# Vision tower kernel: a reordered opening, and attention values computed on token tiles and placed by transfers

**Profile.** The page is one execution under the profiler, slowest core; times in us unless marked ns, Lnnn a source line. Parts: engine busy times, 40 slices in busy tenths (PEclk is TensorE's granted clock), DMA queues, the critical chain, the costliest instruction groups (busy, mean ns, idle before and its releaser), DMA issues. The chain is left out here.

```text
span 628.8 us, 11650 instructions
## 1 busy us (share of the span) xinstructions
PE 563.8 (90%) x4471; PEld 420.5 (67%) x4471; DVE 356.8 (57%) x965; ACT 225.8 (36%) x536; POOL 177.3 (28%) x229
## 2 busy tenths in 40 slices
PE   3199899999999999999999999999999989999390
PEld 2175577776777788767667778767777767778140
DVE  2126576675467754784487664864577656435430
ACT  2112455323166532231384523231665232270040
POOL 5005564322335203203254121123352120100103
PEclk9999979999999999999999999999999999999696
DMA  9590130000100010040100100101740008822100
GB/s 236 95 304 1 39 77 3 1 1 1 40 2 2 2 39 1 2 115 1 40 1 3 40 1 0 42 0 40 257 147 2 2 0 291 292 71 94 58 3 7
DMA packets 23354, 36.95 MB, mean 59 GB/s; under 512 B 2726, under 2 KB 18824, under 8 KB 23295
## 3 DMA queue, kind: packets, MB, share of 16 engines
q1 hardware_dynamic: 20546, 34.19, 17.6%
q10 hardware_dynamic: 1774, 1.49, 0.8%
q0 software_dynamic: 976, 0.47, 0.6%
HBM read 30.99 MB, written 5.59 MB: 58 GB/s over the span
## 5 line engine op out<-in xcount | busy, mean ns | idle before, releaser
L851 PE MATMUL ps<-a2T,glu_area 128*128 128x296 f32 x352 | 89.3, 414 | 2.8 <-ACT a2T L1033 2.8
L851 PEld LDWEIGHTS ps<-a2T,glu_area 128*128 128x128 f32 x352 | 66.3, 190 | 23.1 <-issue 3.1
L874 PE MATMUL ps<-a2T,gate_area 128*128 128x296 f32 x256 | 72.3, 421 | 2.1 <-ACT a2T L1030 1.9
L884 PE MATMUL ps<-gate_area,hid 128*128 128x256 f32 (+1 forms) x320 | 73.3, 383 | 0.0
L1242 POOL TENSOR_TENSOR mix<-mix,share 128x592 f32<-128x592 f32 x32 | 40.2, 1255 | 102.3 <-DVE share L1446 102.3
L884 PEld LDWEIGHTS ps<-gate_area,hid 128*128 128x128 f32 (+1 forms) x320 | 57.0, 182 | 11.4
L874 PEld LDWEIGHTS ps<-a2T,gate_area 128*128 128x128 f32 x256 | 45.6, 190 | 17.0 <-issue 5.7
L744 PE MATMUL ps<-front,hid 128*128 128x256 f32 (+1 forms) x240 | 55.8, 389 | 0.7 <-issue 0.7
L863 PE MATMUL ps<-glu_area,hid 128*128 128x256 f32 (+1 forms) x240 | 54.4, 379 | 0.0
L744 PEld LDWEIGHTS ps<-front,hid 128*128 128x128 f32 (+1 forms) x240 | 44.0, 186 | 11.0 <-issue 2.5
L863 PEld LDWEIGHTS ps<-glu_area,hid 128*128 128x128 f32 (+1 forms) x240 | 43.2, 182 | 11.6 <-issue 4.5
(11 more groups left out here) (186 smaller groups left out, 893.9 us busy)
## 6 DMA issues: line engine op xcount, KB each, us to landing
front<-in_x SPq DMA_DIRECT2D x11, 576.0 KB, 5.7
mix<-in_L_ffn_exp_wo SPq DMA_DIRECT2D x7, 512.0 KB, 11.1
front<-in_L_ffn_exp_wi SPq DMA_DIRECT2D x3, 1024.0 KB, 8.8
front<-in_L_ffn_exp_wo SPq DMA_DIRECT2D x6, 512.0 KB, 10.2
mix<-in_L_ffn_exp_wi SPq DMA_DIRECT2D x3, 1024.0 KB, 10.4
glu_area<-in_L_ffn_exp_wi SPq DMA_DIRECT2D x2, 1024.0 KB, 7.0
glu_area<-in_L_attn_w SPq DMA_DIRECT2D x3, 640.0 KB, 7.1
token_rows<-y SPq DMA_DIRECT2D x3, 528.0 KB, 3.0
```

What stands on the lines that cost most here:

```text
L851: mm = pe.matmul(bank(kind, g, i)[:, 0:HALF], w[:, k, :], a2T[:, k, n * HALF:(n + 1) * HALF], start=(k == 0), stop=(k == DM - 1))
L874: mm = pe.matmul(bank("gate", g, i)[:, 0:HALF], gwi_s[:, k, f * P:(f + 1) * P], yT[:, k, n * HALF:(n + 1) * HALF], start=(k == 0), stop=(k ...
L884: mm = pe.matmul(bank("logit", g, t)[0:n, 0:D], hidT[:, f, a:a + n], gwo_s[:, f, :], start=(f == 0), stop=(f == FT - 1))
```

**Starting point.**

| what | value |
|---|---|
| time, median of 3 runs | 632.5 us (631.21 to 634.28) |
| the profiled execution: its own time, its span | 630.75 us, 628.8 us |
| granted TensorE clock, mean of the span | 0.978 |
| TensorE products busy | 563.8 us (90%) |
| VectorE busy | 356.8 us (57%) |
| ScalarE busy | 225.8 us (36%) |
| GpSimd busy | 177.3 us (28%) |

**Reference program.**

```python
h = concat([cls, patches @ W.T + b]) + pos_enc           # 64 x 37 x 256
x = layernorm(h); a = layernorm(x) * ln1_g + ln1_b
q, k, v = rope(a @ wq), rope(a @ wk), a @ wv             # 16 heads of 16
x1 = x + (softmax(causal(q k^T / 4)) @ v) @ wo
b = layernorm(x1) * ln2_g + ln2_b
h = h + x1 + (silu(b @ w1) * (b @ w3)) @ w2
y = layernorm(h)                                         # gate and experts
out = h + sum over the top 2 of 8 experts of weight * (selu(y @ wi + bi) @ wo + bo)
```

**Change tried.** Two things are done. In the opening the loads are issued in another order (identity, first pixels, token weights, other pixels; the class, bias and position rows head the ScalarE queue; the other constants and small rows come from SyncE once the second pixels have landed). TensorE turns the first channel before the token weights, and runs three embedding tiles before the position table. All pixels of group 1 are turned ahead of the first mix, whose steps take all five embedding tiles of group 1. The fill of the expert lists is issued later.

The values are computed tile by tile (128 tokens, all columns of use), copied by ScalarE into dense rows in a part of the hidden buffer that is free then, and SyncE places them into the pair layout by transfers inside the chip's memory: each of the 20 runs of an image's rows within a tile is one transfer. Attention and the writers of the hidden buffer wait for these in two batches.

```diff
 def setup_jobs():
-    return [("wt", 0, k) for k in range(PK)] + channel(0, 0) + channel(0, 1) + channel(0, 2) + [("small", 0, 0)] + each_tile("table", 0)
+    return channel(0, 0) + [("wt", 0, k) for k in range(PK)] + channel(0, 1) + channel(0, 2)
 def values(g):
-    return [("v", g, i) for i in range(PAIRS // 2)]
+    return each_tile("v", g)
+def image_parts(t):
+    first, n = TILES[t]
+    for b in range(first // SEQ, (first + n - 1) // SEQ + 1):
+        a, e = max(first, b * SEQ), min(first + n, (b + 1) * SEQ)
+        yield b, a - b * SEQ, a - first, e - a
+VALUE_BATCHES = (range(0, 2), range(2, NT))
 def head_jobs():
     return (
-        each_tile("embed", 0) + [("a1", 0, 0), ...
+        [("embed", 0, 0), ("embed", 0, 1), ("embed", 0, 2)] + each_tile("table", 0) + [("small", 0, 0), ("embed", 0, 3), ("embed", 0, 4)]
+        + [("a1", 0, 0), ("a1", 0, 1), ("a1", 0, 2), ("qk", 0, 0), ("qk", 0, 1), ("qk", 0, 2), ("a1", 0, 3), ("a1", 0, 4), ("qkT", 0, 0), ("qk", 0, 3)]
+        + channel(1, 0) + [("qkT", 0, 1), ("qk", 0, 4), ("qkT", 0, 2)] + channel(1, 1) + [("v", 0, 0), ("v", 0, 1), ("qkT", 0, 3)]
+        + channel(1, 2) + [("v", 0, 2), ("v", 0, 3), ("qkT", 0, 4), ("v", 0, 4)]
     )
-EMBED_STEPS = (3, 5, 7)
+EMBED_STEPS = (0, 1, 3, 5, 7)
...
-            sp.dma_start(con[:], const[:, 0:C_KEPT]).then_inc(con_in, 16)
+            sp.dma_start(con[:, 0:P], const[:, 0:P]).then_inc(con_in, 16)
+            load_pixels(0, 0)
             sp.dma_start(wnat, tok_W.rearrange("(m p) f -> p m f", p=P)).then_inc(tokw_in, 16)
-            for c in range(CH):
-                load_pixels(0, c)
+            load_pixels(0, 1)
+            load_pixels(0, 2)
+            sp.wait_ge(x_in[1], 16)
+            sp.dma_start(con[:, P:C_KEPT], const[:, P:C_KEPT]).then_inc(rest_in, 16)
...
+            def place_values(g):
+                for h, tiles in enumerate(VALUE_BATCHES):
+                    for t in tiles:
+                        read_of(sp, "v", g, t)
+                        for b, first, at, n in image_parts(t):
+                            row = PITCH * (b % 2) + first
+                            sp.dma_start(V[row:row + n, b // 2, :], v_rows[t][at:at + n, :]).then_inc(v_in[h], 16)
...
-                to = bank("v", g, i)
-                for p in range(2):
-                    for k in range(DM):
-                        for j in range(2):
-                            a = (4 * i + 2 * p + j) * SEQ
-                            mm = pe.matmul(to[PITCH * j:PITCH * (j + 1), p * D:(p + 1) * D], a1T[:, k, a:a + PITCH], wv_s[:, k, :],
-                                           start=(k == 0), stop=(k == DM - 1), skip_group_check=True)
+                for k in range(DM):
+                    mm = pe.matmul(bank("v", g, t)[0:n, 0:D], a1T[:, k, a:a + n], wv_s[:, k, :], start=(k == 0), stop=(k == DM - 1))
...
             act.dma_start(pos_rows, pos_enc[0]).then_inc(pos_in, 16)
             act.dma_start(first_rows[0:1, :], cls_token[0]).then_inc(pos_in, 16)
             act.dma_start(first_rows[1:SEQ, :], tok_b.rearrange("(a n) -> a n", a=1).to_broadcast([SEQ - 1, D])).then_inc(pos_in, 16)
+            act.dma_start(pick_row, const[0:SEQ, C_PICK:C_DIGITS]).then_inc(pick_in, 16)
...
             def hidden(g, i):
                 n, f = i // FT, i % FT
+                if f == GLU:
+                    dve.wait_ge(v_in[n], 16 * PARTS[n] * min(g + 2, GROUPS))
```

More of the change, by code:

```diff
@@ L127, in setup_jobs @@
 def setup_jobs():
-    return [("wt", 0, k) for k in range(PK)] + channel(0, 0) + channel(0, 1) + channel(0, 2) + [("small", 0, 0)] + each_tile("table", 0)
+    return channel(0, 0) + [("wt", 0, k) for k in range(PK)] + channel(0, 1) + channel(0, 2)
 def values(g):
-    return [("v", g, i) for i in range(PAIRS // 2)]
+    return each_tile("v", g)
[5 more added lines that the diff above has]
+VALUE_BATCHES = (range(0, 2), range(2, NT))
+PARTS = [sum(len(list(image_parts(t))) for t in tiles) for tiles in VALUE_BATCHES]
 def head_jobs():
     return (
-        each_tile("embed", 0) + [("a1", 0, 0), ("a1", 0, 1), ("a1", 0, 2), ("qk", 0, 0), ("qk", 0, 1), ("qk", 0, 2), ("a1", 0, 3), ("a1", 0, 4)]
-        + [("qkT", 0, 0), ("qk", 0, 3), ("qkT", 0, 1), ("qk", 0, 4), ("qkT", 0, 2), ("v", 0, 0), ("qkT", 0, 3), ("v", 0, 1), ("qkT", 0, 4),
-           ("v", 0, 2), ("v", 0, 3)]
+        [("embed", 0, 0), ("embed", 0, 1), ("embed", 0, 2)] + each_tile("table", 0) + [("small", 0, 0), ("embed", 0, 3), ("embed", 0, 4)]
+        + [("a1", 0, 0), ("a1", 0, 1), ("a1", 0, 2), ("qk", 0, 0), ("qk", 0, 1), ("qk", 0, 2), ("a1", 0, 3), ("a1", 0, 4), ("qkT", 0, 0), ("qk", 0, 3)]
+        + channel(1, 0) + [("qkT", 0, 1), ("qk", 0, 4), ("qkT", 0, 2)] + channel(1, 1) + [("v", 0, 0), ("v", 0, 1), ("qkT", 0, 3)]
+        + channel(1, 2) + [("v", 0, 2), ("v", 0, 3), ("qkT", 0, 4), ("v", 0, 4)]
     )
 MIX_STEPS = PAIRS + 2
-EMBED_STEPS = (3, 5, 7)
+EMBED_STEPS = (0, 1, 3, 5, 7)
 def gates(g, first, last):
@@ L153, in beside @@
     if g == 0:
-        if s < CH:
-            return [], [], channel(1, s)
         if s in EMBED_STEPS:
@@ L215, in unit_jobs @@
         yield from (("embed", f, 0), ("embed", f, 1), ("embed", f, 2))
-    elif fresh:
-        yield ("embed", f, 3)
     yield from (("a2", g, 0), ("a2", g, 1), ("a2", g, 2))
@@ L220, in unit_jobs @@
         yield ("embed", f, 3)
-    if fresh:
         yield ("embed", f, 4)
@@ L360, in build @@
         XC = PATCH * SIDE
-        front = Area("front", 2 * XC + 2 * GRID * P + QK_RING * 2 * D + 2 * 2 * D + DM * (GT + PAST) + PK * D + NT * D + DM * 2 * D + DM * D)
+        front = Area("front", 2 * XC + 2 * GRID * P + QK_RING * 2 * D + 2 * 2 * D + DM * GT + PK * D + NT * D + DM * 2 * D + DM * D)
         xin = front.cut(2 * XC).rearrange("p (b n) -> p b n", b=2)
@@ L365, in build @@
         swapped = front.cut(2 * 2 * D).rearrange("p (b n) -> p b n", b=2)
-        a1T = front.cut(DM * (GT + PAST)).rearrange("p (k n) -> p k n", k=DM)
+        a1T = front.cut(DM * GT).rearrange("p (k n) -> p k n", k=DM)
         WT = front.cut(PK * D).rearrange("p (k n) -> p k n", k=PK)
@@ L403, in build @@
         hidT = hid_area[:].rearrange("p (f n) -> p f n", f=FT)
+        v_last = sb("v_last", [P, D])
+        v_rows = [hidT[:, GLU + t % 2, t // 2 * HALF:t // 2 * HALF + D] for t in range(NT - 1)] + [v_last[:]]
         gT = hidT[:, 0:GLU, :]
@@ L495, in build @@
         waits_passed = sem("waits_passed")
-        con_in = sem("con_in")
+        con_in = sem("identity_in")
+        rest_in = sem("other_constants_in")
         setup_in = sem("setup_in")
@@ L520, in build @@
         kx_ready = sem("kx_ready")
+        v_in = [sem(f"values_in{h}") for h in range(2)]
         kT_ready = sem("kT_ready")
@@ L617, in load_pixels @@
                 sp.dma_start(dst[0:GI * GRID, :], x_rows[c, g * GI:(g + 1) * GI]).then_inc(done, 16)
-            sp.dma_start(con[:], const[:, 0:C_KEPT]).then_inc(con_in, 16)
+            sp.dma_start(con[:, 0:P], const[:, 0:P]).then_inc(con_in, 16)
+            load_pixels(0, 0)
             sp.dma_start(wnat, tok_W.rearrange("(m p) f -> p m f", p=P)).then_inc(tokw_in, 16)
-            for c in range(CH):
-                load_pixels(0, c)
+            load_pixels(0, 1)
+            load_pixels(0, 2)
+            sp.wait_ge(x_in[1], 16)
+            sp.dma_start(con[:, P:C_KEPT], const[:, P:C_KEPT]).then_inc(rest_in, 16)
+            for at, v in ((S_G1, ln1_g), (S_B1, ln1_b), (S_G2, ln2_g), (S_B2, ln2_b), (S_GB, gate_bi)):
+                n = v.shape[0] // P
+                sp.dma_start(small_rows[at:at + n, :], v.rearrange("(n p) -> n p", p=P)).then_inc(rows_in, 16)
+            sp.dma_start(small_rows[S_EB:S_EB + EXPERTS * FT, :], exp_bi.rearrange("e (n p) -> (e n) p", p=P)).then_inc(rows_in, 16)
+            sp.dma_start(con_setup, const[:, C_KEPT:C_PICK]).then_inc(setup_in, 16)
+            sp.dma_start(token_digits, const[:, C_DIGITS:C_ALL]).then_inc(digits_in, 16)
             sp.dma_start(wqk_s[:, :, 0:D], wq.rearrange("(k p) n -> p k n", p=P)).then_inc(proj_in, 16)
@@ L626, in _ @@
             sp.sem_inc(h2_out, PRIMED)
-            sp.wait_ge(const_ready, 3)
-            sp.dma_start(rows[TOKENS:TOKENS + SLOTS, :], zero_rows).then_inc(row_out, 16)
             for c in range(2):
@@ L631, in _ @@
                 load_pixels(1, c)
+            sp.wait_ge(xp_ready, CH + 1)
+            load_pixels(1, 2)
+            sp.wait_ge(const_ready, 3)
+            sp.dma_start(rows[TOKENS:TOKENS + SLOTS, :], zero_rows).then_inc(row_out, 16)
             sp.dma_start(wo_s[:], wo.rearrange("(k p) n -> p k n", p=P)).then_inc(unit_in, 16)
@@ L654, in store_rows @@
                 store(sp, rows, y, g, row_out)
-            load_next(1, 2)
+            place_values(0)
             load_next(2, 0)
@@ L659, in _ @@
             store_result(0)
+            place_values(1)
             load_next(2, 2)
@@ L664, in _ @@
             store_result(1)
+            place_values(2)
             load_next(3, 2)
```

(133 more changed lines are left out.)

**Estimate beforehand.** TensorE was taken to bound the kernel almost everywhere, but to idle in the opening. 632.5 - 16 (opening) - 9.8 (values) + 3 (given back) made about 609.5 us; forecast 609, 8 times in 10 between 602 and 617.

**Effect.** Run time went down by 2.7%.

The changed kernel takes 615.62 us (median of 4 runs, 613.57 to 619.16) against 633.12 us: a ratio of 0.973, with a 95% interval of 0.9691 to 0.9769, so 17.5 us less. The profiled execution took 616.27 us, its span is 614.2 us.

The account below looks back on a forecast made before the run.

Parts of the forecast that it names:

- The bias rows hold the opening: Opening: TensorE stands still 12.69 us because VectorE waits 14.66 us for the bias rows, last in a crowded queue.
- All pixels turned at 16 to 17 us, embedding and table done at 36, 16 us won: Opening at the pace of pixel loads: pixels turned at 16 to 17 us instead of 33, end near 36 instead of 52.5.
- The values give 9.8 us, 2.4 per group: Values on tiles: 80 passes, like the output projection's 19.3 us, instead of 256 passes in 29.1 us; 9.8 us less.
- The transfers run beside the first steps of attention: Values' transfers overlap the first steps of attention, which read values only from step 3 on.
- The way to a slower kernel that the prediction named: 80 small transfers behind weight loads on one queue hold attention 8 us or more per group; about 640 us; slower: 0.03.
- Give back 3 us: Group 1's pixels in the head: VectorE must fit three copies of about 1 us; values no longer fill the wait for keys.

**Why the prediction was right, and where it was off.**

The prediction was 609 us, between 602 and 617; 615.6 was measured, inside the range but near its slow end. The main cause of the gain is what it named: bias and class rows at the end of ScalarE's queue held VectorE, and through it TensorE, until 26.7 us, and the values cost 29.1 us in 256 passes where 80 passes of 18.5 us do. With the rows first in their queue and nothing else done but the small rows turned later, the kernel took 623.68 us, and all stages came 9.3 us sooner. With the tile values and their transfers besides, and one pixel load issued ahead of those transfers, it took 613.53 us, 10 us less again; the changed kernel, whose opening is reordered throughout, took 615.62, and the two intervals overlap. So one queue's order and the values account for all that was gained.

- *The bias rows hold the opening: right.* VectorE added them at 8.82 us instead of 26.72.
- *All pixels turned at 16 to 17 us, embedding and table done at 36, 16 us won: mis-sized, the main miss.* The estimate took the arrival of the pixels for the end of the turning, and set the arrival early. The rate that it went by, 768 KB of token weights and 576 KB of pixels by 11.04 us, gives 20.5 us for 2.5 MB; 16 comes out only if the 364.5 KB of constants loaded with them count too. Measured, VectorE got the second channel at 16.28 us, and the third landed at about 18.4 us (15.2 us after its issue at 3.23). The copies, transposes and copies out of two channels still followed, and the embedding began at 23.08 us, 6 to 7 us later than forecast. Luck took some of that back: embedding and table were to stay at their length, and took 17.7 us instead of 19.3. They ended at 40.8 us: 11.7 us were won, and with the rows alone put first 9.3.
- *The values give 9.8 us, 2.4 per group: right, a little low.* TensorE's time for them fell from 29.1 to 18.5 us; each of groups 1 to 3 came 2.7 to 2.8 us sooner over its values. Before, each pair of images cost the work of one full-width tile, eight pairs a group; now it is five tiles, and 5/8 of 29.1 is 18.2. The half-width passes had cost 0.114 us each, the full ones 0.231, which fits two half-width passes running beside each other. The Trainium skill (TensorEngine Tiling (Array Packing), "When to Use Tiling") counts a stationary operand of 64 columns as twofold column tiling, and this trace agrees.
- *The transfers run beside the first steps of attention: right.* No product of the changed kernel is seen to wait for them. But the 20 transfers of a group fill SyncE's queue for about 20 us (17 of them 17.17 us, from 58.56 us on). With early rows, tile values and a pixel load of group 1 issued behind those transfers, TensorE waited 14.1 us for these pixels and the kernel took 629.45 us; with that one load issued ahead of them it took 613.53. With the values changed alone and the load behind, the kernel took 640.78 us, slower than before. The way to a slower kernel that the prediction named, small transfers in one queue that hold attention, is real in part: the harm came through what stands behind the transfers, not through attention. The change avoids it by loading the pixels of group 1 early.
- *Give back 3 us: too small, about 5.* In the rest of group 0 the lead shrank from 11.7 to 10.4 us although 2.6 us of values fell away there: 4 us. TensorE idled 3.6 us in the head instead of 0.9, and 4.1 in the first unit instead of 0.8. The 4 us are a net and not the price of these waits alone, as the clock differed too: in the first mix the granted clock was 0.91 before and 1.00 after, in the first unit 1.00 and 0.97. Putting the two embedding tiles back into that unit removed its 3.2 us wait, but the first mix's scores waited 5.8 us instead of 2.6, just as much more; from the first scores to the next group's values the kernel gained 0.3 us. So these tiles are filling for either place, not a cause. A further 1.3 us was not foreseen: in the second mix the first pixel transposes now wait for attention to leave their bank. Values that use five banks a group instead of four shift the rotation, and these transposes, which before followed the last scores' use of a bank, now follow the last attention products. The wait stands in all five traces with tile values and in neither of the two without (the kernel before, and early rows alone); a rotation set otherwise was not tried.

Summed as it was measured: 11.7 in the opening and 10.7 in the values, less 4 in group 0 and about 1.3 in the bank, is 17.1, against 17.5 in the medians. The prediction had 16, 9.8 and 3 (its sum is 609.7 and not 609.5, which changes nothing).

**What to carry to other kernels.**

Before a whole opening is reordered, look which single load the longest wait ends on: here 74 KB of rows at the tail of a crowded queue were worth 9.3 us, and the rest of the reordering won 2.7 us that were lost again by the next group's values. When loads bound an opening, count the work that still follows the last arrival. Small transfers cost their queue about 1 us each here, so ask what stands behind them; and a job that takes another number of buffers from a shared rotation moves every later job to another predecessor.

**What the runs showed of the hardware.**

- The ten table products took 4.63 us when they followed 33 us in which TensorE was busy for 9.6, and 2.42 us behind 10 us of unbroken embedding. Twelve pixel transposes took 2.18 us in the opening and 1.16 to 1.21 later in the same trace. The granted clock is shown as 1.00 in all these stretches, yet 2.18 us is also what twelve took in the first mix of the kernel before, at a granted clock of 0.50. So this column alone does not tell what products cost in an opening.
- In several places a wait of TensorE cost more than its length, as the granted clock behind it was lower. In the first mix of the kernel before, TensorE waited 2.85 us for pixels; from 79 to 85 us the clock was 0.50, the lower of the two levels (1.2 GHz), and eight transposes of attention's shares (L809) took 1.97 us there against 1.10 from 86.98 us on; the stretch from 60 to 100 us shows 0.91. The kernels with early rows alone, and with early rows, tile values and the pixels ahead, have a wait of 2.85 us there as well and show 0.91 too. The changed kernel has no such wait in that mix and shows 1.00; its wait of 2.51 us in the first unit ended at 107.4 us, and from 110 to 115 us its clock was 0.75; the stretch from 100 to 160 us shows 0.97.
- One transfer inside the chip's memory, of at most 37 rows of 1 KB, took SyncE 0.70 us in the median, up to 1.75, and 17 of them took 17.17 us in all; one pixel load of 576 KB took it 0.61 us. So here the issuing queue's cost went by transfers and not by bytes.
